# The RMS norm and three layer norms of a transformer tower, computed on every partition

## The chip, the cores and the metric

The kernel runs on all 8 cores of one Trainium2 chip. Every core computes 2 of the 16 images alone; nothing is exchanged. The metric is the device time of the slowest core in microseconds. The kernel before takes 68.07 us, the median of 3 runs (67.84 to 68.19).

## The reference, cut to what matters

```python
def _layernorm(x, axis=-1, eps=1e-05):
    m = jnp.mean(x, axis=axis, keepdims=True)
    v = jnp.var(x, axis=axis, keepdims=True)
    return (x - m) / jnp.sqrt(v + eps)

# _L0_attn_ref: differential attention over the 8 heads of each token
    a = attn1 - lam * attn2                       # (b, s, 8 heads, 32)
    rms = jax.lax.rsqrt(jnp.mean(a * a, axis=-1, keepdims=True) + EPS)
    a = a * rms * ln_w + ln_b
    a = a * (1.0 - LAMBDA_INIT)
    return a.reshape(b, s, E) @ Wo
# _L0_ffn_ref: x @ weight.T plus a pooled x @ disha
# _L1_attn_ref: causal attention, 16 heads of 16
# _L1_ffn_ref: top-1 of 4 experts (256 -> 1024, gelu, -> 256), residual, layer norm with gamma, beta

    h = _L0_tok_ref(x, ...)                       # 36 patches of 768 values -> 256, plus a class token
    h = jnp.concatenate([jnp.broadcast_to(cls_tok, ...), h], axis=1)        # 38 tokens an image
    h = h + _L0_attn_ref(_layernorm(h, axis=-1), ...)
    h = h + _L0_ffn_ref(_layernorm(h, axis=-1), ...)      # layer norm 1 below
    h = h + _L1_attn_ref(_layernorm(h, axis=-1), ...)     # layer norm 2 below
    h = h + _L1_ffn_ref(_layernorm(h, axis=-1), ...)      # layer norm 3 below
    return h
```

## The kernel before, in words

A core holds T = 76 tokens (2 images of 38) of E = 256 features. Behind the first attention the activations lie turned: features on the 128 partitions, in EC = 2 chunks, and the 76 tokens along the free dimension. The five engines run programs that are written out by hand, each in one fixed order, with a semaphore for every hand-over (`wait("name")` and `.then_inc(ev["name"], 1)`), so an instruction that waits holds up all that stands behind it on its engine. There is no scheduler. A `step(...)` on VectorE waits for its own instruction before the next one. All weights are fetched at the start by SyncE in one order.

The program is one long dependent chain: token embedding, first attention, its RMS norm, the output product (`wo0`), layer norm 1, the small FFN (`wf`), layer norm 2, second attention, its output product (`wo1`), layer norm 3 and the router, and then the expert FFN, in which all four experts' up products are accumulated for inputs masked by the router's choice (`xm`). Where TensorE has nothing to do `keep_warm(n)` gives it n products that nobody reads (L296).

A norm needs, for each token, a sum over the features, which lie on the partitions. Before, it goes like this (L321 to L326, L857, L1025):

- `variance`: the squares `sq` are the stationary matrix and a column of 1/256 moves through, so the variance comes out as one column, a token to a partition;
- VectorE adds the epsilon (L857, L869, L936); GpSimd takes the power -0.5 (`power`, L1025);
- `spread`: a product with that column, broadcast, as the stationary matrix and the identity moving lays the result out over all 128 partitions, tokens along the free dimension (L321), for VectorE to multiply with (L860 and L863, L877, L946).

The RMS norm before takes its root on ScalarE (L676) and its reciprocal on VectorE (L841) on 76 x 8 values, a head to a column; VectorE widens them to 256 columns (L842), TensorE turns them (L417), and VectorE multiplies (L848).

Two things around the norms matter below. ScalarE's functions come from tables: a switch between Exp, Sqrt and Gelu is an `ACT_TABLE_LOAD`, and the kernel calls each function once on a dummy ahead of its use to place it (L670, L678, L719). And VectorE centres the second output weights `wo1` (a sum, a scale and two subtractions: L867, L870, L872) while it would wait for layer norm 2.

## Time and profile before

| | |
|---|---|
| median of 3 runs | 68.07 us |
| profiled execution, slowest core | 68.0 us, span 66.2 us |
| TensorE products | 59.5 us, 90% of the span, x500 |
| VectorE | 31.8 us, 48%, x107 |
| ScalarE | 20.8 us, 31%, x59 |
| GpSimd | 14.8 us, 22%, x41 |
| `keep_warm` products (L296) | 13.4 us, x84 |
| expert FFN up products (L580) | 13.5 us, x112 |

Times below are of core 6, the slowest, from the start of its span. TensorE's busy share says little here: part of it is `keep_warm`, and an f32 product shows as two passes ("x4" for two products). What has to be read is, at each hand-over, which engine is late.

### The profile page before, as it was taken

The numbers are of one execution on the slowest core, as the hardware profiler recorded it, in microseconds if no ns is written. First come the engines' busy times: TensorE is split into PE (matmuls) and PEld (weight loads), VectorE is DVE, ScalarE is ACT, GpSimd is POOL, SyncE is SP. The second block draws the span as 40 slices with busy tenths as digits, with TensorE's granted clock in tenths as the row PEclk, the third lists the DMA queues.
The fourth block names the chain that finished last, engine by engine and source line by source line (L and its number), as shares of the span: only waits on it lengthen the run. The fifth ranks groups of instructions, "written<-read, shape, count | busy, mean of one in ns | idle before, by whom it ended". The sixth has DMA issues, their size and how long they took to land.

```text
span 66.2 us, 1305 instructions; the slowest of 8 cores (65.0 to 66.2 us)
## 1 busy us (share of the span) xinstructions
PE 59.5 (90%) x500; PEld 50.5 (76%) x500; DVE 31.8 (48%) x107; ACT 20.8 (31%) x59; POOL 14.8 (22%) x41
## 2 busy tenths in 40 slices
PE   4997988979999989999999999999999999999700
PEld 3663455649999975887877788999999999999500
DVE  1000009389048915207677889579799711000520
ACT  2400001416639939312412612832430111031200
POOL 6900006696202981030400400110000000000030
PEclk9999999999999999999999999999999999999999
DMA  0899999989999999996100000000000000000001
GB/s 0 250 228 185 281 280 349 297 309 280 318 351 351 356 361 317 337 361 243 59 5 0 5 0 0 0 10 0 0 0 0 0 0 0 10 0 0 0 0 50
DMA packets 2470, 9.26 MB, mean 140 GB/s; under 512 B 448, under 2 KB 800, under 8 KB 1696
## 3 DMA queue, kind: packets, MB, share of 16 engines
q1 hardware_dynamic: 2400, 9.11, 43.4%
q10 hardware_dynamic: 64, 0.06, 0.4%
q8 instruction: 4, 0.07, 0.4%
q14 instruction: 2, 0.02, 0.1%
HBM read 9.09 MB, written 0.08 MB: 139 GB/s over the span
## 4 chain that ended last, share of the span: by engine, by line
PE 39%; issue 31%; DMA 16%; SPq 4%; DVE 3%; POOL 2%; POOLq 1%; ACT 0%; DVEq 0%
DMA wqkv_sb<-in_wqkv 16%; PE psum L296 9%; PE psum L305 7%; PE psum L377 3%; PE psum L314 3%; PE psum L463 3%; POOL rstd L1025 2%; SPq L264 2%; PE psum L356 2%; PE psum L403 2%; PE psum L321 1%; SPq L267 1%; PE psum L386 1%; PE psum L505 1%; PE psum L472 1%
## 5 line engine op out<-in xcount | busy, mean ns | idle before, releaser
L296 PE MATMUL psum<-still 128*128 128x256 bf16 x84 | 13.4, 309 | 0.9 <-POOL still L1027 0.9
L580 PE MATMUL psum<-wide,w_sb 128*128 128x128 f32 x112 | 13.5, 275 | 0.0
L580 PEld LDWEIGHTS psum<-wide,w_sb 128*128 128x128 f32 x112 | 13.1, 192 | 0.0
L296 PEld LDWEIGHTS psum<-still 128*128 128x128 bf16 x84 | 9.0, 113 | 3.0 <-POOL still L1027 0.9
L1025 POOL TENSOR_TENSOR rstd<-var,expo 76x1 f32<-76x1 f32 (+2 forms) x5 | 3.0, 605 | 31.6 <-DVE var L1001 19.7
L775 DVE BATCH_NORM_STATS2 stats<-psum 76x6 f32<-76x256 f32 x1 | 0.4, 429 | 8.9 <-PE psum L336 8.9
L596 PE MATMUL psum<-wide,wo_sb 128*128 128x128 f32 x32 | 4.6, 282 | 0.0
L596 PEld LDWEIGHTS psum<-wide,wo_sb 128*128 128x128 f32 x32 | 4.0, 192 | 0.0
L336 PE MATMUL psum<-embed_sb 128*76 128x256 f32 x12 | 3.2, 392 | 0.9 <-DMA embed_sb<-in_embed 0.9
L731 ACT ACTIVATE wide<-up_b 128x76 f32<-128x76 f32 x6 | 1.5, 264 | 7.1 <-DVE up_b L962 7.1
L305 PE MATMUL psum<-wide,wl_sb 128*128 128x128 f32 x24 | 3.7, 287 | 0.0
L356 PE MATMUL psum<-wqkv_sb,hc0T 128*76 128x256 f32 x12 | 3.0, 387 | 0.6 <-DMA wqkv_sb<-in_wqkv 0.4
L336 PEld LDWEIGHTS psum<-embed_sb 128*76 128x76 f32 x12 | 1.7, 158 | 2.2 <-DMA embed_sb<-in_embed 1.8
L997 DVE TENSOR_TENSOR yc<-psum,xbo 128x76 f32<-128x76 f32 x2 | 0.5, 238 | 5.8 <-PE psum L596 5.8
L653 ACT ACTIVATE hc0T<-psum 128x76 f32<-128x76 f32 x2 | 0.4, 234 | 8.9 <-PE psum L347 8.9
L305 PEld LDWEIGHTS psum<-wide,wl_sb 128*128 128x128 f32 x24 | 3.1, 191 | 0.2
L356 PEld LDWEIGHTS psum<-wqkv_sb,hc0T 128*76 128x76 f32 x12 | 1.6, 146 | 1.7 <-DMA wqkv_sb<-in_wqkv 1.2
L1067 POOL TENSOR_TENSOR prodv<-amix,v 76x256 f32<-76x256 f32 x3 | 1.8, 626 | 4.1 <-DVE amix L821 4.1
L305 PE MATMUL psum<-wide,w_sb 128*128 128x128 f32 x16 | 2.6, 295 | 0.1
L962 DVE TENSOR_TENSOR up_b<-psum,b_tok 128x76 f32<-128x76 f32 x5 | 1.2, 234 | 3.1 <-PE psum L580 2.7
L305 PEld LDWEIGHTS psum<-wide,w_sb 128*128 128x128 f32 x16 | 2.1, 190 | 0.5 <-issue 0.5
L377 PE MATMUL psum<-prod,const_sb 76*76 76x64 f32 x32 | 2.3, 231 | 0.0
(201 smaller groups left out, 104.5 us busy)
## 6 DMA issues: line engine op xcount, KB each, us to landing
...
```

Of the source, the lines that this page charges most:

```text
L296: mm(o, still[:, :].to_broadcast([P, P]), still[:, :].to_broadcast([P, WARM]), start=not started, stop=not started, skip_group_check=True)
L305: last = mm(dst[j], w[:, c, j * P:(j + 1) * P], x[:, c, :], start=(c == 0), stop=(c == EC - 1))
L314: last = mm(bank[7][:, 0:TP], neg_row_means[:, c:c + 1].to_broadcast([P, P]), x(c), start=False, stop=(stop and c == EC - 1))
L336: last = mm(o, patches_sb[:, c, :], tok_w_sb[:, c, :], start=(c == 0), stop=(c == PC - 1))
L356: last = mm(o[0:T, 0:E], hc0T[:, c, :], wqkv_sb[:, i, c, :], start=(c == 0), stop=(c == EC - 1))
L377: last = mm(s0[:, 0], ident[0:T, 0:T], prod0[0:T, d].rearrange("p n m -> p (n m)"), start=(k == 0), stop=(k == D0 - 1))
L463: last = mm(value_rows[b], keys, wv1[:, c, :], start=(c == 0), stop=(c == EC - 1))
L580: last = mm(o, w1_sb[:, f, c * NX + e, :], xm[:, e, c, :], start=(e == 0 and c == 0), stop=(f < FB and e == NX - 1 and c == EC - 1))
L596: last = mm(bank[5 + j][:, 0:TP], wo2_sb[:, f, j * P:(j + 1) * P], hT[:, f, :], start=(f == 0), stop=(f == FC - 1))
L731: fn(hT[:, f, 0:T], x, ACT.Gelu).then_inc(ev["ff_ready"], 1)
L1025: return tt(dst, x, exponents, ALU.pow)
L1067: tt(prodv[0:T, m, :].rearrange("p (n e) -> p n e", n=H0), amix[0:T, :, m].unsqueeze(2).to_broadcast([T, H0, V0]), v0[0:T, m * V0:(m + 1) ...
```

## The change

Every norm is now computed broadcast. The stationary matrix is full (`mean_mat`, 128 x 128 of 1/256; for the RMS norm `blk_mat`, which GpSimd builds from `blk`) and the squares move through, so the variance of each token comes out on all 128 partitions, 76 tokens wide. ScalarE takes the root with the epsilon as its bias (`ln_eps`), VectorE the reciprocal. The additions of epsilon, GpSimd's three powers, the three `spread` products, the widening and the turning of the RMS norm are gone. The last layer norm (of the output) stays as it was.

The diff, cut to its core:

```diff
+            def variance_all(dst, sq):
+                for c in range(EC):
+                    last = mm(dst, mean_mat[:, :], sq(c), start=(c == 0), stop=(c == EC - 1))
+                return last
...
# TensorE, RMS norm
-            mm(bank[6][0:T, 0:H0], ident[0:T, 0:T], eps_n[0:T, :], start=True, stop=False, skip_group_check=True)
-            wait("sqv_ready")
-            for c in range(EC):
-                last = mm(bank[6][0:T, c * n:(c + 1) * n], sqv[:, c, :], blk[:, :], start=False, stop=(c == EC - 1),
-                          skip_group_check=True)
-            last.then_inc(ev["ms_done"], 1)
-            keep_warm(7)
-            wait("rms_wide_ready")
-            for c in range(EC):
-                nc.tensor.transpose(rms_out[c][:, 0:T], rms_wide[0:T, c * P:(c + 1) * P],
-                                    ident[0:T, 0:T]).then_inc(ev["rmsb_done"], 1)
-            keep_warm(4)
+            for c in range(EC):
+                mm(ms_out[c], eps_wide[0:T, c * P:(c + 1) * P], ident[0:T, 0:T], start=True, stop=False, is_transpose=True,
+                   skip_group_check=True)
+            wait("blk_ready")
+            for c in range(EC):
+                wait("sqv_ready", c + 1)
+                mm(ms_out[c], blk_mat[:, :], sqv[:, c, :], start=False, stop=True,
+                   skip_group_check=True).then_inc(ev["ms_done"], 1)
+            keep_warm(6)
...
# TensorE, layer norms 1 and 2
-            variance(bank[6][0:T, 16:17], sq1, T).then_inc(ev["var1_done"], 1)
+            variance_all(bank[6][:, 0:T], lambda c: sq1[:, c, :]).then_inc(ev["var1_done"], 1)
...
-            wait("rstd1_ready")
-            spread(bank[3][:, 0:TP], rstd1[0:T, :], ident[0:T, 0:TP]).then_inc(ev["r1b_done"], 1)
...
-            keep_warm(4)
             turned_product(halves(bank[2]), wq1, hc2T, js=(0,), ready="hc2_ready")
             wait("sq2_ready")
-            variance(bank[6][0:TH, 20:21], sq2, TH).then_inc(ev["var2_done"], 1)
+            variance_all(bank[6][:, 0:T], lambda c: sq2[:, c, :].rearrange("p (b k) -> p b k", b=GB)[:, :, 0:S]
+                         ).then_inc(ev["var2_done"], 1)
             turned_product(halves(bank[2]), wq1, hc2T, js=(1,)).then_inc(ev["q1_done"], 1)
             wait("xn1_ready")
+            wait("std2b_ready")
+            variance(bank[6][0:TH, 2 * P:2 * P + 1], sq2, TH).then_inc(ev["var2_done"], 1)
             turned_product(halves(bank[3]), wk1, hc2T, js=(0,))
-            wait("rstd2_ready")
-            spread(bank[6][:, 32:32 + T], rstd2[0:TH, :], both).then_inc(ev["r2b_done"], 1)
             turned_product(halves(bank[3]), wk1, hc2T, js=(1,)).then_inc(ev["k1_done"], 1)
...
# TensorE, layer norm 3
-                last = mm(bank[6][0:T, 16:17], sq3[:, c, :], mean_col[:, :], start=(c == 0), stop=(c == EC - 1))
+                last = mm(bank[6][:, 0:T], mean_mat[:, :], sq3[:, c, :], start=(c == 0), stop=(c == EC - 1))
...
-            wait("rstd3_ready")
-            spread(bank[6][:, 32:32 + TP], rstd3[0:T, :], ident[0:T, 0:TP]).then_inc(ev["r3b_done"], 1)
...
# VectorE
-            step(nc.vector.reciprocal(rms[0:T, :], ms[0:T, :]))
-            nc.vector.tensor_copy(rms_wide[0:T, :].rearrange("p (n e) -> p n e", n=H0), ...)
...
-                stt(out=attnT[:, c, 0:T], in0=aT_sb[:, c, :], scalar=lnwb_s[:, 0:1], in1=rms_out[c][:, 0:T],
+                step(nc.vector.reciprocal(rms[:, c, :], ms[:, c, :]))
+                stt(out=attnT[:, c, 0:T], in0=bank[4 + c][:, 0:T], scalar=lnwb_s[:, 0:1], in1=rms[:, c, :],
...
-            ts(var1[0:T, :], bank[6][0:T, 16:17], LN_EPS, None, ALU.add).then_inc(ev["var1_ready"], 1)
-            wait("r1b_done")
-            wait("ffn_copied")
-            step(tt(ffn_r[:, :, :], ffn_sb[:, :, :], over_chunks(bank[3][:, 0:T]), ALU.mult))
+            wait("std1_ready")
+            step(nc.vector.reciprocal(r1b[:, :], std1b[:, :]))
+            wait("ffn_done")
+            step(tt(ffn_r[:, :, :], chunks(bank[2]), over_chunks(r1b[:, :]), ALU.mult))
...
-            wait("r3b_done")
-            tt(xn3T[:, :, :], hc3T[:, :, :], over_chunks(bank[6][:, 32:32 + T]), ALU.mult).then_inc(ev["xn3_ready"], 1)
+            wait("std3_ready")
+            step(nc.vector.reciprocal(r3b[:, :], std3b[:, :]))
+            tt(xn3T[:, :, :], hc3T[:, :, :], over_chunks(r3b[:, :]), ALU.mult).then_inc(ev["xn3_ready"], 1)
...
# ScalarE
-            fn(sqv[:, :, :], a, ACT.Square).then_inc(ev["sqv_ready"], 1)
-            fn(aT_sb[:, :, :], a, ACT.Copy).then_inc(ev["aT_copied"], 1)
-            fn(ms[0:T, :], bank[6][0:T, 0:H0], ACT.Sqrt).then_inc(ev["ms_ready"], 1)
-            fn(junk[:, 0:1], still[:, 0:1], ACT.Exp)
+            for c in range(EC):
+                fn(sqv[:, c, :], bank[4 + c][:, 0:T], ACT.Square).then_inc(ev["sqv_ready"], 1)
+            for c in range(EC):
+                wait("ms_done", c + 1)
+                fn(ms[:, c, :], ms_out[c], ACT.Sqrt).then_inc(ev["ms_ready"], 1)
...
+            fn(std1b[:, :], bank[6][:, 0:T], ACT.Sqrt, bias=ln_eps[:, :]).then_inc(ev["std1_ready"], 1)
...
             fn(pT[:, PT0:PT1, :], turned[1][0:KR, :].rearrange("p (g n) -> p g n", g=PT1 - PT0),
                ACT.Copy).then_inc(ev["pt_act"], 1)
+            fn(junk[:, 0:1], still[:, 0:1], ACT.Sqrt)
...
+            fn(std3b[:, :], bank[6][:, 0:T], ACT.Sqrt, bias=ln_eps[:, :]).then_inc(ev["std3_ready"], 1)
```

On VectorE, at layer norm 2 and the second attention's scores, there stands before (`wl_sb` holds `wo1`; `rmask`, `km` and `prob` are the masked keys and the scores, `vb` the values, `pT` the turned probabilities):

```order
L867 TENSOR_REDUCE nm_o<-wl_sb 128x2
L869 TENSOR_SCALAR var<-psum 102x1
L870 TENSOR_SCALAR nm_o<-nm_o 128x2
L872 TENSOR_SCALAR wl_sb<-wl_sb,nm_o 128x256 x2
L877 TENSOR_TENSOR rmask<-psum,const_sb 128x304
L882 TENSOR_TENSOR km<-psum,rmask 128x304 x2
L890 TENSOR_REDUCE smx<-psum 128x8 x2
L893 TENSOR_TENSOR prob<-psum,smx 128x304 x2
L901 SCALAR_TENSOR_TENSOR vb<-psum,vscale,const_sb 114x5x48
L903 TENSOR_SCALAR vb<-psum,vscale 38x16
L907 COPY pT<-psum 114x256
```

and of the changed kernel, in the same place:

```order
L872 TENSOR_REDUCE nm_o<-wl_sb 128x2
L874 RECIPROCAL r2b<-std2b 128x76
L875 TENSOR_TENSOR rmask<-r2b,const_sb 128x304
L878 RECIPROCAL rstd<-std 102x1
L882 TENSOR_TENSOR km<-psum,rmask 128x304 x2
L890 TENSOR_REDUCE smx<-psum 128x8 x2
L893 TENSOR_TENSOR prob<-psum,smx 128x304 x2
L895 TENSOR_SCALAR nm_o<-nm_o 128x2
L897 TENSOR_SCALAR wl_sb<-wl_sb,nm_o 128x256 x2
L905 SCALAR_TENSOR_TENSOR vb<-psum,vscale,const_sb 114x5x48
L907 TENSOR_SCALAR vb<-psum,vscale 38x16
L911 COPY pT<-psum 114x256
```

The scaling and subtracting of `wo1`'s means has moved from ahead of `rmask` to between the scores (`prob`) and the values (`vb`).

On ScalarE, from the RMS norm to the router, there stands before:

```order
L673 ACTIVATE sqv<-psum 128x152
L674 ACTIVATE aT_sb<-psum 128x152
L676 ACTIVATE ms<-psum 76x8
L678 ACT_TABLE_LOAD
L678 ACTIVATE junk<-still 128x1
L681 ACTIVATE sq<-wide 128x76 x2
L683 ACTIVATE ffn_sb<-psum 128x152
```

and of the changed kernel, there and at its two new table loads:

```order
L671 ACTIVATE sqv<-psum 128x76 x2
L674 ACTIVATE ms<-psum 128x76 x2
L677 ACTIVATE sq<-wide 128x76 x2
L680 ACTIVATE std1b<-psum,ln_eps 128x76
...
L690 ACTIVATE hc2T_rep<-wide 128x228
L701 ACT_TABLE_LOAD
L701 ACTIVATE junk<-still 128x1
L704 ACTIVATE vscale<-psum 114x2
...
L715 ACTIVATE pT<-psum 114x256
L717 ACT_TABLE_LOAD
L717 ACTIVATE junk<-still 128x1
L720 ACTIVATE wide<-psum 128x76 x2
```

The load of the Exp table moves from behind the RMS norm's root to behind layer norm 2, and a load of the Sqrt table is added ahead of the copies of the turned attention output (L720 there, L713 before).

On TensorE, from layer norm 1 to layer norm 2's keys, there stands before (L305 are the weight products, L314 the running mean, L441 the causal mask):

```order
L326 MATMUL psum<-mean_col,sq 76x1 x2
L305 MATMUL psum<-wide,w_sb 128x128 x2
L314 MATMUL psum<-wide,nm_o 128x128 x2
L321 MATMUL psum<-const_sb,rstd 128x128
L441 MATMUL psum<-causal_b,rowsel_b 128x152 x4
L296 MATMUL psum<-still 128x256 x4
L305 MATMUL psum<-wide,wl_sb 128x128 x2
L326 MATMUL psum<-mean_col,sq 102x1 x2
L305 MATMUL psum<-wide,wl_sb 128x128 x4
L321 MATMUL psum<-const_sb,rstd 128x76
L305 MATMUL psum<-wide,wl_sb 128x128 x2
```

Of the last rows of that piece the changed kernel makes:

```order
L306 MATMUL psum<-wide,wl_sb 128x128 x2
L327 MATMUL psum<-sq,mean_mat 128x76 x2
L306 MATMUL psum<-wide,wl_sb 128x128 x2
L333 MATMUL psum<-mean_col,sq 102x1 x2
L306 MATMUL psum<-wide,wl_sb 128x128 x4
```

The `spread` product among the key products is gone; the old small variance, which is still needed as a column, now stands ahead of both.

## Rows read from the trace of the kernel before

**Rows 1.** The page: TensorE's granted clock in 40 equal slices.

```profile
PEclk9999999999999999999999999999999999999999
```

**Rows 2.** The chain that ended last: start us, us, what.

```profile
43.30 19.63 issue
```

**Rows 3.** Timeline of the RMS norm: start us, us, engine, line, operation, idle before.

```profile
23.98 0.30 ACT L673 ACTIVATE sqv<-psum 128x152 f32<-128x152 f32 x1 [0.88 <-PE psum L403]
24.80 0.17 ACT L676 ACTIVATE ms<-psum 76x8 f32<-76x8 f32 x1 [0.34 <-PE psum L411]
25.00 1.28 ACT L678 ACT_TABLE_LOAD   x1
25.01 0.20 DVE L841 RECIPROCAL rms<-ms 76x8 f32<-76x8 f32 x1 [1.56 <-ACT ms L676]
25.98 0.50 DVE L848 SCALAR_TENSOR_TENSOR wide<-aT_sb,lnwb_s,psum 128x76 f32<-128x76 f32 x2 [0.45 <-PE psum L417]
26.29 0.20 ACT L678 ACTIVATE junk<-still 128x1 f32<-128x1 bf16 x1
26.42 1.95 PE L305 MATMUL psum<-wide,w_sb 128*128 128x128 f32 x12
```

**Rows 4.** Timeline of layer norm 1.

```profile
28.20 0.41 PE L326 MATMUL psum<-mean_col,sq 128*76 128x1 f32 x4
28.72 0.15 DVE L857 TENSOR_SCALAR var<-psum 76x1 f32<-76x1 f32 x1 [0.90 <-PE psum L326]
29.02 0.55 POOL L1025 TENSOR_TENSOR rstd<-var,expo 76x1 f32<-76x1 f32 x1 [3.86 <-DVE var L857]
30.14 0.31 DVE L860 TENSOR_TENSOR ffn_r<-ffn_sb,psum 128x152 f32<-128x152 f32 x1 [1.27 <-PE psum L321]
```

**Rows 5.** Timeline of layer norm 2.

```profile
32.21 0.62 DVE L872 TENSOR_SCALAR wl_sb<-wl_sb,nm_o 128x256 f32<-128x256 f32 x2
32.91 0.44 PE L321 MATMUL psum<-const_sb,rstd 102*128 102x76 f32 x2
33.20 0.65 PE L305 MATMUL psum<-wide,wl_sb 128*128 128x128 f32 x4
33.40 0.47 DVE L877 TENSOR_TENSOR rmask<-psum,const_sb 128x304 f32<-128x304 f32 x1 [0.57 <-PE psum L321]
33.95 0.86 DVE L882 TENSOR_TENSOR km<-psum,rmask 128x304 f32<-128x304 f32 x2
```

**Rows 6.** Timeline between the scores and the turned attention output.

```profile
36.85 0.47 DVE L901 SCALAR_TENSOR_TENSOR vb<-psum,vscale,const_sb 114x240 f32<-114x240 f32 x1
37.53 0.42 DVE L907 COPY pT<-psum 114x256 f32<-114x256 f32 x1
38.10 1.19 PE L519 MATMUL psum<-vb,pT 114*64 114x51 f32 x24
39.88 0.23 ACT L713 ACTIVATE wide<-psum 128x76 f32<-128x76 f32 x1 [1.53 <-PE psum L527]
```

**Rows 7.** Timeline of the router and the first up products.

```profile
43.22 0.30 DVE L942 TENSOR_SCALAR oh_rows<-lcand,lmax 76x96 bf16<-76x96 f32 x1
43.88 0.31 DVE L946 TENSOR_TENSOR xn3T<-hc3T,psum 128x152 f32<-128x152 f32 x1 [0.35 <-PE psum L321]
44.78 1.44 PE L580 MATMUL psum<-wide,w_sb 128*128 128x128 f32 x11
```

**Rows 8.** Groups by form: line, engine, operation, shapes, count, busy us, mean ns, idle before.

```profile
L918 DVE RECIPROCAL rec<-psum 128x9 f32<-128x9 f32 x2 | 0.4, 220 | 0.1
L817 DVE RECIPROCAL inv<-sums 76x8 f32<-76x8 f32 x1 | 0.2, 199 | 0.0
L857 DVE TENSOR_SCALAR var<-psum 76x1 f32<-76x1 f32 x1 | 0.2, 153 | 0.9 <-PE psum L326 0.9
L780 DVE TENSOR_SCALAR var<-mean 76x1 f32<-76x1 f32 x1 | 0.1, 139 | 0.0
L666 ACT ACTIVATE psum<-psum,rstd 76x128 f32<-76x128 f32 x1 | 0.3, 333 | 1.7 <-DVE psum L814 1.7
```

104 lines of the change are left out of this document (51 added, 53 removed).

## The prediction

> **What bounds the kernel now.** I read the chain of waits first. From 43.3 us on it is one piece of 19.63 us in which TensorE issues without waiting [rows 2]: the expert FFN is bound by TensorE, and an edit ahead of it counts by what it does to the first up product, at 44.78 [rows 7]. So the norms have to be read one by one, in the timeline between 24 and 45 us, each time asking which engine's result comes last. The granted clock is at full speed in all slices [rows 1], that is 2.4 GHz, so durations can be carried over. At the RMS norm ScalarE, TensorE and VectorE take turns: squares at 23.98, root at 24.80, reciprocal at 25.01, the scaled attention ready at 26.48, first weight product at 26.42 [rows 3]. At layer norm 1 the variance product starts at 28.20, VectorE adds epsilon at 28.72, GpSimd starts at 29.02, VectorE has the spread result at 30.14 [rows 4]: 1.42 us of hand-overs. At layer norm 2 the same path gives `rmask` at 33.40, but `km` at 33.95 also needs the keys, and TensorE ends those at 33.85 [rows 5]. Lastly the groups by form give unit prices [rows 8].
>
> **The price on which it turns: a reciprocal 76 wide.** Before there is none. The two kinds that are there take 199 ns at 8 elements (SBUF source) and 220 ns at 9 (PSUM source). Operations of one element take 139 and 153 ns from the same sources [rows 8]. So the reciprocal of 8 costs 60 ns above a single element, that of 9 costs 67 ns: 60/7 = 8.6 and 67/8 = 8.4 ns for each further element. If that goes on, 76 elements take 139 + 75 x 8.4 = 0.77 us. The other end: the 60 ns are a fixed surcharge and further elements cost what they cost in a multiplication, (0.47 - 0.31)/152 = 1.05 ns (304 columns [rows 5], 152 [rows 7]), which gives 199 + 71 = 0.27 us. I take 0.77, since the two rows, with sources that differ by 14 ns, agree on the same slope; a flatter reading, fixed part 155 and 6 ns an element, gives 0.61. The Trainium skill (page "VectorE: DVE Perf Modes", section "First, the fixed hardware budget") says that the reciprocal is an iterative divide with a repeat count of 8; by that rule the long price holds, and without it one would lean to 0.27 and to a faster kernel.
>
> **RMS norm.** Removed: the copy, the widening, the turning (VectorE's second operand comes from 25.98). Added: two reciprocals of 76 and two multiplications in one row on VectorE, since each reciprocal is a `step` and stands between the two. Squares of one chunk take 0.23 us, as ScalarE's 76-wide copy from PSUM does [rows 6]: 24.21. Square to root was 24.80 - 24.28 = 0.52 with four passes; two wider passes, 0.45: root 24.66 to 24.89. VectorE starts 0.04 later, 24.93, and needs 2 x (0.77 + 0.29 + gaps of 0.03) = 2.2: 27.1, against 26.48. The output product's first chunk is over by then; what is left behind the second is 6 passes instead of the 8 that started at 26.42, at 0.12 to 0.13 us each (11 in 1.44 [rows 7]): 27.14 + 0.75 = 27.89 against 26.42 + 1.0 = 27.42. **+0.5 us** (with 0.27: -0.5; with 0.61: +0.2). `eps_wide` (256 instead of 8 columns, some 0.2 us more) and the copy of `blk_mat` lie in idle time of VectorE, whose wait ahead of 25.01 is 1.56 us [rows 3], and of GpSimd ahead of the first attention's products.
>
> **Layer norm 1.** Four passes of 76 columns for four of one column: 0.6 (0.65 for 128 columns [rows 5]) for 0.41, +0.2: the root starts at 28.92. It has a pointer as bias; the nearest row with a pointer is 333 ns at 128 columns [rows 8], for 76 I take 0.30. Reciprocal 29.26 to 30.03, multiplication at 30.07 instead of 30.14. **-0.1 us** (with 0.27: -0.5): root and reciprocal give back nearly all that GpSimd (0.55), the spread product and their hand-overs cost. The four `keep_warm` products that go stood in a wait and cost nothing.
>
> **Layer norm 2.** The path to `rmask` gets no longer. If it spends 1.42 us behind the variance, as at layer norm 1, it begins at 33.40 - 1.42 = 31.98; now it takes 0.1 for the wider variance, 0.3 for the root, 0.77 for the reciprocal and 0.1 of hand-overs, so `rmask` starts at 33.25 instead of 33.40. But `km` waits for the keys, whose end is set by TensorE: the spread product (0.44 with its tail [rows 5]) goes, the small variance of about the same length comes, and the wide one adds 0.1. With the small reciprocal of `rstd2` ahead of `km`: **+0.15 us**, whatever the reciprocal costs. The Exp table's load falls into ScalarE's wait ahead of `vscale`.
>
> **The centring of `wo1`.** Its scale (0.16) and two subtractions (0.62 [rows 5]), together 0.8 us, hid in the wait for `rmask`. Now they stand ahead of `vb`, on the path: `vb` would start at 36.85 + 0.8, and `pT`, which ended at 37.95 with TensorE's products starting at 38.10 [rows 6], ends at about 38.7, less a short gap. **+0.6 us** (0.45 to 0.65, as instructions overlap by a little). Of the 0.8 only the 0.15 of slack is hidden.
>
> **Table loads.** One more, ahead of the copies of the turned attention output. It starts behind ScalarE's own `pT` copy, which ended 1.53 us ahead of 39.88, at 38.35 [rows 6], takes 1.28 and 0.20 for the dummy (25.00 to 26.29, and the dummy at once behind it [rows 3]): 39.85, while its user started at 39.88 before [rows 6] and is due 0.6 later now. Hidden, **0**; but without the 0.6 it would be hardly hidden. The Trainium skill ("ScalarE: Activation LUTs", "What ACT_TABLE_LOAD costs") counts a drain of about 1.4 us with every switch; the row shows none, the next instruction starts 0.01 us after the load. By the page the sum would be 0.7 higher.
>
> **Layer norm 3.** The old path began 1.42 ahead of `xn3T`, at 42.46; with 0.2 for the wider variance and 0.3 for the root the latter is ready at 43.0 and hides behind the router's one-hot rows, whose last ends at 43.52 [rows 7]. Then the reciprocal, 0.77, so `xn3T` starts at 44.33 for 43.88, and the first masked input, which is as wide and takes another 0.31, is there at 45.0 (before, 44.5); TensorE, which drops a spread product and has wider variances (about 0), stood ready at 44.78 [rows 7]. **+0.2 us** (with 0.27: 0).
>
> **Sum.** 0.5 - 0.1 + 0.15 + 0.6 + 0.2 = +1.35 us on the profiled 68.0 us (its span 66.2): 69.35; that execution lies 0.07 below the median of the runs, 68.07, so I say **69.3 us**. The terms' own ends, reciprocal 0.61 and centring 0.45, give +0.2 - 0.25 + 0.15 + 0.45 + 0.05 = +0.6; half a dozen new hand-overs of 0.03 to 0.1 more than I count, on top of 1.35, give +1.9: 68.5 to 69.9.
>
> **Rivals.**
> - A reciprocal of 76 costs 0.27. For it: the multiplications' 1.05 ns an element. Against: the 60 and 67 ns above. Then -0.5 - 0.5 + 0.15 + 0.6 + 0 = -0.25, and if the centring costs 0.45 and the small variance nothing, -0.5: **67.6 us**, faster. 13%.
> - The clock. TensorE now waits for VectorE's reciprocals from about 25.4 to 27.1 with only two passes in between, and eleven `keep_warm` products there have become six and four later ones none; before, with them, the clock is full [rows 1]. If the chip grants 1.2 GHz for the passes of both layer norms' products, some 35 passes of 0.12 us take twice as long and a part of it is on the path: another 1.5 us, **70.8 us**. Against: no wait is longer than 1.1 us. 7%.
> - The drain of a table switch, which decides once ScalarE comes more than 0.6 us late to the turned output: **70.0 us**. 3%.
> - The gains and losses cancel: reciprocal near 0.5 with the centring half hidden, **68.1 us**. 9%.
>
> **How the numbers follow.** My forecast (68.5 to 69.9) has 68%, the rivals 13, 7, 3 and 9. A measurement of this kernel tells about 0.5% from no change, that is 67.73 to 68.41. Faster: the first rival, 0.14 with a little of the last. Within: the last, 0.08. Slower: the rest, 0.78. The range leaves out the first rival and the clock: 68.0 to 70.1.
>
> **What would show it.** In the changed kernel's profile: the 76-wide reciprocals' mean ns (about 770, above 600 at least); the scaled attention ready 0.6 us later than 26.48; the time from the first layer norm's variance product to `ffn_r` within 0.1 us of 1.94; `km` started by TensorE's keys, not by `rmask`; the products with the values starting 0.6 us later after the scores than before, behind VectorE's `pT`; ScalarE's Sqrt load over before the turned output; the first up product started by VectorE. I am wrong if the reciprocal costs near 300 ns, if the clock row shows a slice below full speed in mid-kernel, or if `vb` waits for something else that I have not seen, so that the centring is free.

## Result, and the profile after

The changed kernel takes **69.08 us**, the median of 4 runs (68.86 to 69.47), beside 68.13 us for the kernel before in the same series (4 runs, 67.84 to 68.32). The ratio is 1.0154, with a 95% interval of 1.0108 to 1.0201: slower by 0.95 us. The forecast was 69.3 us and slower by more than 0.5%. In some series below part of the executions was disturbed and took several per cent longer; the ratios leave those out and the medians do not, so go by the ratios.

The page of the changed kernel, of its slowest core:

```profile
span 67.7 us, 1288 instructions; the slowest of 8 cores (66.4 to 67.7 us)
PE 60.0 (89%) x487; PEld 51.4 (76%) x487; DVE 34.2 (51%) x109; ACT 23.3 (34%) x65; POOL 13.3 (20%) x39
PEclk9999999999999997579999999999999999999998
```

VectorE and ScalarE each do 2.4 and 2.5 us more, and GpSimd 1.5 us less. TensorE's row is the surprise: three slices in mid-kernel are below full speed, where the kernel before has none [rows 1]. This is core 5, in one execution, and it has to be kept apart from the change's own cost. The other seven cores have a granted clock of 1.00 from 22 to 34 us, so below I read core 2, whose clock is 1.00 throughout. To compare kernels, each time is counted from the start of the squares of the RMS norm, 23.98 before [rows 3] and 23.68 on core 2 of the changed kernel. So counted, the undisturbed cores of a kernel agree within 0.02 us at most milestones and within 0.03 at all, far better than two timed runs do.

| us behind the squares' start | before | changed | what has been added up to here |
|---|---|---|---|
| scaled attention ready | 2.50 | 2.92 | 0.42 |
| residual `hc1` (ahead of layer norm 1) | 3.84 | 4.18 | 0.34 |
| `ffn_r` starts | 6.16 | 6.39 | 0.23 |
| `rmask` starts | 9.42 | 9.34 | -0.08 |
| `km` starts | 9.97 | 10.32 | 0.35 |
| scores' subtraction `prob` starts | 11.97 | 12.31 | 0.34 |
| products with the values start | 14.12 | 15.13 | 1.01 |
| `hc3T` starts | 17.29 | 18.15 | 0.86 |
| `xn3T` starts | 19.90 | 21.06 | 1.16 |
| first up product starts | 20.80 | 21.78 | 0.98 |

The first up product is the last milestone that moves by much: from there to the end of the span it is 21.43 to 21.46 us on the cores of the kernel before and 21.48 to 21.52 on those of the changed one. So the change costs 0.98 us on an undisturbed core, and some 0.05 behind that. The medians give 0.95.

**RMS norm.** Timeline of the changed kernel, core 2 (start us, us, engine, line, operation, idle before):

```profile
23.68 0.36 ACT L671 ACTIVATE sqv<-psum 128x76 f32<-128x76 f32 x2 [0.88 <-PE psum L410]
24.50 0.46 ACT L674 ACTIVATE ms<-psum 128x76 f32<-128x76 f32 x2 [0.47 <-PE psum L420]
24.77 0.63 DVE L853 RECIPROCAL rms<-ms 128x76 f32<-128x76 f32 x1 [1.50 <-ACT ms L674]
25.43 0.30 DVE L854 SCALAR_TENSOR_TENSOR wide<-psum,lnwb_s,rms 128x76 f32<-128x76 f32 x1
25.65 0.62 DVE L853 RECIPROCAL rms<-ms 128x76 f32<-128x76 f32 x1
26.65 1.75 PE L306 MATMUL psum<-wide,w_sb 128*128 128x128 f32 x10 [0.31 <-DVE wide L854]
```

Squares to root takes 0.82 us, as it did before [rows 3]. Then the two reciprocals and two multiplications stand in one row on VectorE, 24.77 to 26.60, and TensorE waits for the last of them. A reciprocal of 76 takes 0.62 to 0.63 us.

**Layer norm 1**, same view: from the variance product to `ffn_r` 1.83 us, where it was 1.94 [rows 4].

```profile
28.24 0.64 PE L327 MATMUL psum<-sq,mean_mat 128*128 128x76 f32 x4
28.98 0.32 ACT L680 ACTIVATE std1b<-psum,ln_eps 128x76 f32<-128x76 f32 x1 [0.82 <-PE psum L327]
29.40 0.63 DVE L863 RECIPROCAL r1b<-std1b 128x76 f32<-128x76 f32 x1 [1.54 <-ACT std1b L680]
30.07 0.32 DVE L865 TENSOR_TENSOR ffn_r<-psum,r1b 128x152 f32<-128x152 f32 x1
```

**Layer norm 2.** `rmask` is early; `km` waits 0.43 us for the keys. On TensorE the small variance stands ahead of them, with no idle time shown (rows of TensorE and of VectorE, by start):

```profile
32.40 0.49 PE L333 MATMUL psum<-mean_col,sq 128*102 128x1 f32 x4
32.75 1.14 PE L306 MATMUL psum<-wide,wl_sb 128*128 128x128 f32 x8
33.02 0.48 DVE L875 TENSOR_TENSOR rmask<-r2b,const_sb 128x304 f32<-128x304 f32 x1
33.99 0.93 DVE L882 TENSOR_TENSOR km<-psum,rmask 128x304 f32<-128x304 f32 x2 [0.43 <-PE psum L306]
```

**The centring, and the table load behind it:**

```profile
35.99 0.85 DVE L893 TENSOR_TENSOR prob<-psum,smx 128x304 f32<-128x304 f32 x2
36.75 0.16 DVE L895 TENSOR_SCALAR nm_o<-nm_o 128x2 f32<-128x2 f32 x1
36.94 0.87 DVE L897 TENSOR_SCALAR wl_sb<-wl_sb,nm_o 128x256 f32<-128x256 f32 x2
37.74 0.46 DVE L905 SCALAR_TENSOR_TENSOR vb<-psum,vscale,const_sb 114x240 f32<-114x240 f32 x1
38.78 0.27 DVE L916 COPY pT<-psum 38x128 f32<-38x128 f32 x1
38.81 1.04 PE L519 MATMUL psum<-vb,pT 114*64 114x51 f32 x24 [0.58 <-DVE pT L911]
39.74 0.20 ACT L717 ACTIVATE junk<-still 128x1 f32<-128x1 bf16 x1
40.43 0.23 ACT L720 ACTIVATE wide<-psum 128x76 f32<-128x76 f32 x1 [0.49 <-PE psum L527]
```

`vb` starts 1.75 us behind the scores' subtraction; before it was 36.85 - 35.95 = 0.90. TensorE, which did not wait there before [rows 6], now waits 0.58 us for VectorE's `pT`. In return its products with the values take 1.04 instead of 1.19 us. The likely reason is that the turned copies are further on when it starts: VectorE's last one ends 0.24 us behind that start (39.05), and before it ended 0.57 behind (38.67, by the row below). ScalarE is ready at 39.94, 0.49 us ahead of the turned output: the added load is hidden. The row of the kernel before, core 6:

```profile
38.40 0.27 DVE L912 COPY pT<-psum 38x128 f32<-38x128 f32 x1
```

**Layer norm 3.** The reciprocal follows the one-hot rows at once, and TensorE's weight load then waits 0.2 us for the first masked input, in the row below. TensorE itself is ready at 45.38.

```profile
44.08 0.61 DVE L948 RECIPROCAL r3b<-std3b 128x76 f32<-128x76 f32 x1
44.73 0.32 DVE L949 TENSOR_TENSOR xn3T<-hc3T,r3b 128x152 f32<-128x152 f32 x1
45.45 0.63 PEld L578 LDWEIGHTS psum<-wide,w_sb 128*128 128x128 f32 x5 [0.22 <-DVE wide L953]
```

### The profile page after: what moved, and what is told of

The parts are those of the page before. It is cut to its first block, busy times and chain, and to the rows that moved or that the text cites. A ratio compares the mean times of both kernels' runs of the same rounds, so it can differ in the third digit from the quotient of the medians.

```text
span 67.7 us, 1288 instructions; the slowest of 8 cores (66.4 to 67.7 us)
## 1 busy us (share of the span) xinstructions
PE 60.0 (89%) x487; PEld 51.4 (76%) x487; DVE 34.2 (51%) x109; ACT 23.3 (34%) x65; POOL 13.3 (20%) x39
## 4 chain that ended last, share of the span: by engine, by line
issue 40%; PE 34%; DMA 10%; DVE 5%; ACT 3%; POOL 1%; SPq 1%; POOLq 1%; DVEq 0%; ACTq 0%
DMA embed_sb<-in_embed 10%; PE psum L297 7%; PE psum L306 7%; PE psum L363 4%; PE psum L384 3%; PE psum L327 2%; DVE rms L853 2%; PE psum L343 2%; PE psum L410 2%; PE psum L462 1%; PE psum L393 1%; SPq L265 1%; PE psum L471 1%; DVE r1b L863 1%; POOL vb L1091 1%
## 5 line engine op out<-in xcount | busy, mean ns | idle before, releaser
L578 PE MATMUL psum<-wide,w_sb 128*128 128x128 f32 x112 | 13.6, 276 | 0.1
L578 PEld LDWEIGHTS psum<-wide,w_sb 128*128 128x128 f32 x112 | 13.1, 192 | 0.2 <-DVE wide L953 0.2
L297 PE MATMUL psum<-still 128*128 128x256 bf16 x75 | 12.1, 313 | 0.9 <-POOL still L1030 0.9
L297 PEld LDWEIGHTS psum<-still 128*128 128x128 bf16 x75 | 8.2, 114 | 2.8 <-POOL still L1030 0.9
L1028 POOL TENSOR_TENSOR rstd<-var,expo 76x2 f32<-76x2 f32 (+1 forms) x2 | 1.3, 632 | 26.4 <-DVE var L1004 26.1
L306 PE MATMUL psum<-wide,w_sb 128*128 128x128 f32 x16 | 4.0, 400 | 0.8 <-DVE wide L854 0.8
L306 PEld LDWEIGHTS psum<-wide,w_sb 128*128 128x128 f32 x16 | 3.2, 283 | 1.5 <-issue 0.8
L1091 POOL TENSOR_TENSOR vb<-v,const_sb 114x240 f32<-114x240 f32 x1 | 0.6, 616 | 13.1 <-ACT v L709 13.1
```

The lines of the kernel that those rows point to most:

```text
L297: mm(o, still[:, :].to_broadcast([P, P]), still[:, :].to_broadcast([P, WARM]), start=not started, stop=not started, skip_group_check=True)
L306: last = mm(dst[j], w[:, c, j * P:(j + 1) * P], x[:, c, :], start=(c == 0), stop=(c == EC - 1))
L578: last = mm(o, w1_sb[:, f, c * NX + e, :], xm[:, e, c, :], start=(e == 0 and c == 0), stop=(f < FB and e == NX - 1 and c == EC - 1))
```

## The experiments

Times "behind the squares" are of undisturbed cores, as in the table above. In the expectations "up" is the start of a later group of up products (46.81 in the profile of before, 22.83 behind the squares), some 2.1 us behind the first one, and it moves with it.

### What the reciprocal costs by its width

```diff
+            for n in (1, 8, 16, 38, 76, 152):
+                step(nc.vector.reciprocal(b_out[:, 0:n], b_in[:, 0:n]))
+            wait("mean_done")
+            for n in (9, 76):
+                step(nc.vector.reciprocal(b_out[:, 0:n], bank[7][:, 0:n]))
+            step(tt(b_out[:, 0:76], b_in[:, 0:76], b_in[:, 76:152], ALU.mult))
```

(near the end of VectorE's program)

> The changed kernel with nine unused operations on VectorE while it waits for the last down products: reciprocals 1, 8, 16, 38, 76 and 152 wide from SBUF, 9 and 76 wide from PSUM, and one multiplication of 76. From the 199 ns at 8 and 623 at 76 I expect 149 + 6.24 ns an element: 155, 199, 249, 386, 623 and 1098. The price that the prediction used, 8.4 ns an element, would give 769 at 76 and 1400 at 152, a fixed surcharge 199 + 1.05 an element above 8. From PSUM about 15 ns more.

Measured, groups by form (line, engine, operation, shapes, count, busy us, mean ns):

```profile
L1002 DVE RECIPROCAL b_out<-b_in 128x152 f32<-128x152 f32 x1 | 1.1, 1103 | 0.0
L1002 DVE RECIPROCAL b_out<-b_in 128x76 f32<-128x76 f32 x1 | 0.6, 628 | 0.0
L1002 DVE RECIPROCAL b_out<-b_in 128x38 f32<-128x38 f32 x1 | 0.4, 391 | 0.0
L1002 DVE RECIPROCAL b_out<-b_in 128x8 f32<-128x8 f32 x1 | 0.2, 204 | 0.0
L1002 DVE RECIPROCAL b_out<-b_in 128x1 f32<-128x1 f32 x1 | 0.2, 155 | 0.0
L1008 DVE TENSOR_TENSOR b_out<-b_in 128x76 f32<-128x76 f32 x1 | 0.2, 241 | 0.0
```

From 38 to 76 elements it is (628 - 391)/38 = 6.24 ns an element, from 76 to 152 (1103 - 628)/76 = 6.25: a straight line, 149 + 6.25 n ns. A reciprocal of one element costs 155 ns, while my slope of 8.4 ns started from 139 ns, the price of another operation of one element. The 16 ns between the two, spread over 7 elements, are the whole error. From PSUM it is 4 ns more at 76 (632 ns) and about 15 at 9 (220, where the line gives 205). The Trainium skill ("VectorE: DVE Perf Modes", "First, the fixed hardware budget") describes the reciprocal as an iterative divide with a repeat count of 8; at the 0.96 GHz of the same page ("Specifications") that would be an estimated 8.3 ns an element. The rows say 6.25, which is six cycles, and they decide. What agrees is that the price grows steeply with the width, to 628 ns at 76 where a multiplication takes 241.

The run's time, 69.61 us (one run, before 68.07), is not the changed kernel's. The 3.8 us of added operations cost nothing, as they end 1.83 us ahead of the sums that VectorE waits for; but `km` stalls in this kernel, which is told of below, and the first up product comes at 22.13.

### The centring

Two kernels, one the mirror of the other. The first is the changed kernel with the centring back in the wait for layer norm 2:

```diff
             step(red(nm_o1[:, :], wo1, AX, ALU.add))
+            step(ts(nm_o1[:, :], nm_o1[:, :], -1.0 / E, None, ALU.mult))
+            for c in range(EC):
+                last = ts(wo1[:, c, :], wo1[:, c, :], nm_o1[:, c:c + 1], None, ALU.add)
+            last.then_inc(ev["wo1_ready"], 1)
...
                    rows_max[c].unsqueeze(3).to_broadcast([P, RG, HR, S]), ALU.subtract).then_inc(ev["s1_sub"], 1)
-            step(ts(nm_o1[:, :], nm_o1[:, :], -1.0 / E, None, ALU.mult))
-            for c in range(EC):
-                last = ts(wo1[:, c, :], wo1[:, c, :], nm_o1[:, c:c + 1], None, ALU.add)
-            last.then_inc(ev["wo1_ready"], 1)
```

> The changed kernel with one part undone: the scale and the two subtractions of wo1's means stand ahead of the wait for layer norm 2 on VectorE again. My account of the changed kernel's profile (an undisturbed core, from the squares of the RMS norm to the start of the products with the values: 15.13 us for 14.12 before, of which 0.68 arise between the scores and that start): those 0.68 us go, 0.16 of which the kernel gave back later, so the time falls by 0.5 to 0.65 us, to 68.4 to 68.6. In the trace the start of the products is bound by TensorE again, 14.45 after the squares. Rival (the values' mask waits for something else, the centring was free): within 0.1 us of 69.1.

The milestones: the products with the values start at 14.47 (expected 14.45) and the first up product at 21.27 instead of 21.78, -0.51. The time doesn't follow: the ratio is 1.0158 (1.0075 to 1.024), as large as the changed kernel's. Of the three executions in the ratio, two (69.73 and 69.77) have a single core with a mean clock of 0.975 and a span of 67.9 and 68.0 us, while most cores have about 66.6. The third, without such a core, took 69.16 us with a longest span of 67.4, which is also more than the 0.5 would leave. The median over all cores of those executions does follow: a span of 66.7 us where the kernel before has 66.2 in the same series, +0.5, while the changed kernel's further series, on another chip, has 66.9 beside 65.8, +1.1. The milestones and the median core confirm the 0.5; the slowest core, which makes the time, doesn't show it in three executions, and as a forecast of the time it was a miss.

The second is the kernel before with the same lines moved the other way:

```diff
             step(red(nm_o1[:, :], wo1, AX, ALU.add))
...
-            step(ts(nm_o1[:, :], nm_o1[:, :], -1.0 / E, None, ALU.mult))
-            for c in range(EC):
-                last = ts(wo1[:, c, :], wo1[:, c, :], nm_o1[:, c:c + 1], None, ALU.add)
-            last.then_inc(ev["wo1_ready"], 1)
...
                    rows_max[c].unsqueeze(3).to_broadcast([P, RG, HR, S]), ALU.subtract).then_inc(ev["s1_sub"], 1)
+            step(ts(nm_o1[:, :], nm_o1[:, :], -1.0 / E, None, ALU.mult))
+            for c in range(EC):
+                last = ts(wo1[:, c, :], wo1[:, c, :], nm_o1[:, c:c + 1], None, ALU.add)
+            last.then_inc(ev["wo1_ready"], 1)
```

> The kernel before with only that one part done: the centring behind the scores' subtraction. My account: +0.5 to +0.65 us, 68.6 to 68.8, since TensorE waits for pT; rmask does not start earlier by more than 0.05, as it waits for the spread product. Rival (part of the loss in the changed kernel comes from its other waits, not from the centring alone): under +0.3 us.

First up product at 21.35 instead of 20.80, +0.55, although `km` starts 0.12 earlier; ratio 1.008 (1.0042 to 1.0118), which is the same 0.55 us. TensorE gets the wait that the changed kernel has (timeline, core 0):

```profile
38.51 1.04 PE L519 MATMUL psum<-vb,pT 114*64 114x51 f32 x24 [0.78 <-DVE pT L907]
```

One expectation failed: `rmask` starts 0.13 earlier, not at most 0.05. GpSimd's power for layer norm 2 takes 0.56 us here, and 0.69 where the two subtractions of the centring run on VectorE beside it (core 0 of the kernel before, then of this one):

```profile
31.59 0.69 POOL L1025 TENSOR_TENSOR rstd<-var,expo 102x1 f32<-102x1 f32 x1 [2.61 <-DVE var L869]
31.88 0.56 POOL L1025 TENSOR_TENSOR rstd<-var,expo 102x1 f32<-102x1 f32 x1 [2.61 <-DVE var L869]
```

So the centring was not wholly free before either. Moved behind the scores it costs 0.5 to 0.6 us, half of the whole loss, and that has nothing to do with the way in which the norms are computed.

### The RMS norm as before

The changed kernel with the RMS norm of before (76 x 8 values, widened and turned) and all else as changed.

```diff
-                fn(ms[:, c, :], ms_out[c], ACT.Sqrt).then_inc(ev["ms_ready"], 1)
+            fn(ms[0:T, :], bank[6][0:T, 0:H0], ACT.Sqrt).then_inc(ev["ms_ready"], 1)
...
-                step(nc.vector.reciprocal(rms[:, c, :], ms[:, c, :]))
+            step(nc.vector.reciprocal(rms[0:T, :], ms[0:T, :]))
+            nc.vector.tensor_copy(rms_wide[0:T, :]..., rms[0:T, :].unsqueeze(2)...).then_inc(ev["rms_wide_ready"], 1)
```

> The changed kernel with the RMS norm of before, the three layer norms still broadcast. My account (two reciprocals of 0.62 us and two multiplications in a row on VectorE): the scaled attention is ready 2.50 us after the squares instead of 2.93, and the last sum hc1 3.84 instead of 4.18, so the time falls by 0.34 us, to 68.7 to 68.8. No core shows a clock below full speed between 20 and 40 us. Rival (the clock is what costs, the slowest core of an execution being one that loses 1.2 us to it): over 0.6 us less.

`hc1` is ready at 3.84 (-0.34) and `rmask` at 9.00 (-0.34), as the theory says. But `km` starts at 10.38 and the gain is gone: first up product at 21.78, ratio 1.0142 (1.0074 to 1.0211). The chain of waits, core 0 (start us, us, what), shows where:

```profile
32.87 1.01 PE psum L308 x8
...
33.93 0.45 issue
34.38 0.49 DVE km L892
```

The keys end at 33.88, and VectorE's row ahead, the small reciprocal, ended at 33.54. Nothing that the profile shows holds `km` back, and it starts 0.45 us late, on all 8 cores. The same instruction starts 0.46 us late in the run with the reciprocals of all widths, and in none of the other kernels. Both programs differ from the changed kernel's ahead of `km` (here the RMS norm, there one more memset), but so do others that don't stall. The fetching of VectorE's instructions is a guess, and the trace doesn't bear it out: a packet of 16 KB of the instruction queues starts 9.34 us behind the squares on core 0 of this kernel and 10.41 on core 3, with the stall in the same place on both, and one starts at 9.71 on core 0 of the changed kernel, without a stall. The cause stays open. The gain expected in the time was a miss.

### Layer norm 2: keys first

The changed kernel with the small variance behind the keys, its root and reciprocal later to match:

```diff
             wait("xn1_ready")
-            wait("std2b_ready")
-            variance(bank[6][0:TH, 2 * P:2 * P + 1], sq2, TH).then_inc(ev["var2_done"], 1)
             turned_product(halves(bank[3]), wk1, hc2T, js=(0,))
             turned_product(halves(bank[3]), wk1, hc2T, js=(1,)).then_inc(ev["k1_done"], 1)
+            wait("std2b_ready")
+            variance(bank[6][0:TH, 2 * P:2 * P + 1], sq2, TH).then_inc(ev["var2_done"], 1)
```

> The changed kernel with the small variance behind the keys on TensorE, and its root and reciprocal behind km. The keys then end 0.5 us earlier and km starts when rmask is ready: 9.34 + 0.47 = 9.85 after the squares instead of 10.32. The scores wait for TensorE's products with the values, which end no earlier: first up product within 0.1 us of 23.87. If km were what the scores wait for, it would be 0.4 us earlier.

`km` starts at 9.85 instead of 10.32, 0.5 us behind `rmask`, which sets it now. The first up product comes at 21.52, -0.26, and the one run took 68.79 us (before 68.07). I had expected less at the end: part of the 0.47 is lost again at the scores, but not nearly all. So in the changed kernel layer norm 2 cost its 0.12 by the queue on TensorE, not by its reciprocal, and there was 0.26 to be had.

### Layer norm 3 as before

```diff
-            step(nc.vector.reciprocal(r3b[:, :], std3b[:, :]))
-            tt(xn3T[:, :, :], hc3T[:, :, :], over_chunks(r3b[:, :]), ALU.mult).then_inc(ev["xn3_ready"], 1)
+            wait("r3b_done")
+            tt(xn3T[:, :, :], hc3T[:, :, :], over_chunks(bank[6][:, 32:32 + T]), ALU.mult).then_inc(ev["xn3_ready"], 1)
```

(with the column variance, GpSimd's power and the `spread` product of before)

> The changed kernel with layer norm 3 as before (column variance, GpSimd's power, spread). My account: xn3T 0.30 us earlier after hc3T than in the changed kernel (2.60 instead of 2.91), and the first up product 0.18 us earlier (5.54 behind hc3T instead of 5.71), which is what the reciprocal of 0.61 behind the router's rows costs. If layer norm 3 were free there, under 0.05.

`xn3T` starts 0.30 us earlier, the first up product 0.11 and the later group 0.17; 69.19 us in one run (before 68.12). VectorE has 0.3 us less to do, and two thirds of it wait for TensorE, which has the `spread` product again.

### Is the reciprocal on the path? Three for one at layer norm 1

```diff
             step(nc.vector.reciprocal(r1b[:, :], std1b[:, :]))
+            step(nc.vector.reciprocal(r1b[:, :], r1b[:, :]))
+            step(nc.vector.reciprocal(r1b[:, :], r1b[:, :]))
```

> The changed kernel with the reciprocal of layer norm 1 taken three times (it returns to the first value), a measure of the path: two more of 0.63 us with 0.03 between them. If the reciprocal is what comes last in layer norm 1, ffn_r and everything behind it up to the first up product is 1.3 us later (ffn_r 7.7 instead of 6.39 after the squares, up 25.2 instead of 23.87). If ScalarE or TensorE were last, less than that.

On the two cores with an undisturbed clock `ffn_r` starts 1.33 us later and the later group of up products 1.30: two more reciprocals (2 x 0.63) and their hand-overs, one for one on the path. The run took 72.86 us (before 68.07), since on the other six cores the clock fell. The page's clock row of core 2, and three stretches of it (from and to us, length, busy us of PE, PEld, DVE, ACT and POOL, granted clock, DMA share, GB/s):

```profile
PEclk9999999999999999996555999999999999999997
30.00:32.00 2.00, 0.32 (x3) 0.35 (x4) 1.90 (x7) 0.38 (x3) 0.00 (x0) 1.00 0.58 233
32.00:34.00 2.00, 2.00 (x14) 2.00 (x12) 0.94 (x2) 0.65 (x3) 0.00 (x0) 0.57 0.10 41
34.00:36.00 2.00, 2.00 (x12) 2.00 (x11) 0.83 (x3) 1.68 (x4) 0.00 (x0) 0.50 0.05 12
```

TensorE is busy for 0.32 of 2 us while VectorE takes its reciprocals (its wait is 1.95 us), then it is busy throughout, at half clock (0.50, that is 1.2 GHz). That was the rival of the forecast, made to happen. A wait of this kind is not enough by itself, though: core 1 has TensorE busy for only 0.16 of the same 2 us and keeps a clock of 1.00.

### Can filled waits keep the clock up?

The same fall, smaller, is in the changed kernel's profiled execution. Windows of core 5 of the changed kernel:

```profile
25.00:26.00 1.00, 0.46 (x2) 0.30 (x2) 0.96 (x3) 0.00 (x0) 0.00 (x0) 1.00 0.89 311
26.00:27.00 1.00, 0.82 (x4) 0.82 (x5) 0.17 (x2) 0.00 (x0) 0.00 (x0) 0.67 1.00 344
27.00:28.00 1.00, 1.00 (x6) 0.84 (x4) 0.43 (x2) 0.27 (x1) 0.00 (x0) 0.50 1.09 360
29.00:30.00 1.00, 1.00 (x7) 1.00 (x7) 0.00 (x0) 0.30 (x1) 0.00 (x0) 0.62 1.07 360
```

and of core 6 of the kernel before, the stretch with the reciprocal in it:

```profile
25.00:26.00 1.00, 0.98 (x10) 0.65 (x8) 0.51 (x3) 1.00 (x1) 0.15 (x1) 1.00 0.88 295
```

Core 3 of the changed kernel has the same wait and keeps its clock:

```profile
25.00:26.00 1.00, 0.46 (x2) 0.30 (x2) 0.96 (x3) 0.00 (x0) 0.00 (x0) 1.00 1.00 344
26.00:27.00 1.00, 0.94 (x6) 0.74 (x6) 0.24 (x2) 0.07 (x1) 0.00 (x0) 1.00 0.98 352
```

TensorE is busy for 0.46 of that microsecond instead of 0.98, on the core that falls and on one that doesn't alike. On core 5 the clock is at half from about 26.3 to 29.8 (0.67 and 0.62 are windows that are half clock in part). It reaches `ffn_r` 1.20 us behind its neighbours (7.59 behind the squares instead of 6.39) and stays 1.20 us behind to the end. The Trainium skill ("TensorE: Matmul & The Clock Gate", "What's actually happening") explains such a fall by a gate that passes half of the pulses once TensorE has been idle; the two levels of the rows, 1.00 and 0.50, agree. Of idleness the rows of core 5 show two waits ahead of the fall, of 0.52 and 0.32 us.

The experiment gives TensorE `keep_warm` products in these waits, 5 more ahead of the output product, 5 between its two halves and 4 ahead of layer norm 2's products:

```diff
-            keep_warm(6)
+            keep_warm(11)
             wait("wide_clear")
             for j in range(EC):
-                turned_product(wo_out, wo0, attnT, js=(j,), ready="attn_ready").then_inc(ev["wo_done"], 1)
+                for c in range(EC):
+                    if j == 0 and c == 1:
+                        keep_warm(5)
+                    wait("attn_ready", c + 1)
+                    last = mm(wo_out[j], wo0[:, c, j * P:(j + 1) * P], attnT[:, c, :], start=(c == 0), stop=(c == EC - 1))
+                last.then_inc(ev["wo_done"], 1)
...
+            keep_warm(4)
             pe.wait_ge(d_l1, 16)
```

> The changed kernel with more products that nobody reads in the waits that the reciprocals open on TensorE: 11 instead of 6 behind the sums of squares, 5 more ahead of the second chunk's output product, and 4 again ahead of layer norm 2. Nothing of the computation moves: first up product 23.9 us after the squares on a core at full clock, so the median span of the cores is as in the changed kernel (66.9). If the waits are what let the clock fall to half in mid-kernel (on one of eight cores in the changed kernel's profile, on six of eight with the three reciprocals), no core has a mean clock of 0.97 to 0.98 here, and the slowest core is under 67.5. If the clock falls by chance, it does so here too.

The waits are filled (TensorE is busy for the whole of the microsecond from 25 to 26 on cores 0, 3 and 6) and the milestones don't move (first up product 21.79). The ratio is 1.0139 (1.0107 to 1.017), and in 4 executions no core's mean clock is under 0.983. The changed kernel went along once more, on the same chip:

> The changed kernel itself beside it on the same chip. 1.015 times the kernel before, as measured. Under the theory of the waits some of its executions show one core with a mean clock near 0.975 and a span of 67.7 to 68.0; under chance as many as in the run with filled waits.

Ratio 1.0199 (1.012 to 1.0279). One of its 4 executions has two cores at 0.972, and takes 70.09 us; the others take 69.08 to 69.17. Both series together: 2 of 8 executions of the changed kernel with a fallen core, none of 4 with filled waits. The kernel with the centring early, whose waits ahead of layer norm 1 are the changed kernel's, had one in two of its three. That points the right way, but the executions are too few to prove that the filling helps.

Nor are fallen cores the changed kernel's alone. In the series with the centring, on another chip, 5 of 19 executions of the kernel before have a core with a mean clock of 0.951. Where such a core fell is shown by three kept profiles of that series, one of them the kernel before with the centring late: one core each is at half clock in the token embedding, far ahead of every norm (clock row of its core 4):

```profile
PEclk9999855579999999999999999999999999999999
```

TensorE had been busy on these three cores for 0.05, 0.13 and 0.23 of the 2 us ahead (6 to 8 us). So every fall in mid-program whose place is known stands behind a stretch in which TensorE waited, and not every such wait brings one. Where the cores with 0.975 fell, no profile shows.

### The other way to a broadcast root: ScalarE alone

With the logarithm, -0.5 times it, and the exponential, ScalarE gives 1/sqrt without VectorE. One table set holds both functions, and it is loaded once by hand, so the loads between that one and Gelu's go too. The centring is early in this kernel.

```diff
-            fn(std1b[:, :], bank[6][:, 0:T], ACT.Sqrt, bias=ln_eps[:, :]).then_inc(ev["std1_ready"], 1)
+            step(fn(std1b[:, :], bank[6][:, 0:T], ACT.Ln, bias=ln_eps[:, :]))
+            fn(r1b[:, :], std1b[:, :], ACT.Exp, scale=-0.5).then_inc(ev["std1_ready"], 1)
...
-            step(nc.vector.reciprocal(r1b[:, :], std1b[:, :]))
```

(likewise for the RMS norm and layer norms 2 and 3)

> The changed kernel with the centring early, and without reciprocals and roots in these norms: ScalarE computes exp(-0.5 * ln(x)) as two operations from one table set, so that only two table loads are left (one at the start, one ahead of Gelu). Per norm 0.32 + 0.27 us on ScalarE for 0.32 there and 0.62 on VectorE. My account, against the kernel before: RMS norm -0.5, layer norm 1 -0.4 to -0.5, layer norm 2 +0.1, layer norm 3 0 to -0.1: 67.1 to 67.5. If the reciprocals were not what is late in these norms, it would be no better than the run with the centring alone, 68.4 to 68.6.

Ratio 0.9929 (0.9898 to 0.996), first up product at 20.33: faster than both kernels, by less than I expected. The exponential takes 0.27 us where the reciprocal took 0.63:

```profile
L687 ACT ACTIVATE std1b<-psum,ln_eps 128x76 f32<-128x76 f32 x1 | 0.3, 323 | 0.8 <-PE psum L327 0.8
L688 ACT ACTIVATE r1b<-std1b 128x76 f32<-128x76 f32 x1 | 0.3, 266 | 0.0
```

`rmask` starts 1.62 us earlier than in the changed kernel, `km` only 0.89. What is late is TensorE, whose small variance waits for ScalarE, with the keys behind it (timeline, core 0):

```profile
31.01 0.65 PE L306 MATMUL psum<-wide,wl_sb 128*128 128x128 f32 x4
31.98 0.49 PE L333 MATMUL psum<-mean_col,sq 128*102 128x1 f32 x4 [0.31 <-ACT r2b L704]
32.33 1.14 PE L306 MATMUL psum<-wide,wl_sb 128*128 128x128 f32 x8
```

The next kernel has the keys first, by the edit shown above:

> The kernel with the exponential of the logarithm and the early centring, and now the small variance of layer norm 2 stands behind the keys on TensorE, so the keys do not wait for it. In the run before it, rmask was ready at 7.72 + 0.47 us after the squares, km started at 9.43 only, behind the keys, and TensorE had waited 0.31 us for the wide root ahead of the small variance. My account: the keys end 0.7 us earlier, but the scores come behind the products with the values on TensorE, which stand in one row with the small variance, so only the 0.31 us are won: first up product 22.0 instead of 22.36 after the squares; 67.3 to 67.7 where the kernel before gives 68.2 to 68.5. Rival (the scores wait for km and the whole order moves): up to 0.7 us less.

The median is **67.04 us**, the ratio 0.983 (0.9772 to 0.9888): the fastest version of all, 1.7% below the kernel before. The first up product comes at 19.60, 0.73 before that of the last kernel. I had expected about half of it. Twelve passes now run in one piece:

```profile
30.63 1.55 PE L306 MATMUL psum<-wide,wl_sb 128*128 128x128 f32 x12
32.01 0.44 PE L333 MATMUL psum<-mean_col,sq 128*102 128x1 f32 x4
```

They end 1.55 us behind their start, at 32.18. In the last kernel the same twelve passes went from 31.01 to 33.47, 2.46 us. Of the 0.91 more, 0.31 is the wait and 0.35 the small variance (31.98 to 32.33); the rest is that four passes and eight take 0.65 and 1.14 us apart, and 1.55 in one piece.

### Only what pays: layer norms 1 and 2

The changed kernel with the RMS norm and layer norm 3 as before, the centring early and the keys first: the four edits above in one kernel. Of the changed kernel's reciprocals two are left:

```diff
-                step(nc.vector.reciprocal(rms[:, c, :], ms[:, c, :]))
...
             step(nc.vector.reciprocal(r1b[:, :], std1b[:, :]))
...
             step(nc.vector.reciprocal(r2b[:, :], std2b[:, :]))
...
-            step(nc.vector.reciprocal(r3b[:, :], std3b[:, :]))
```

> Only layer norms 1 and 2 broadcast, with root and reciprocal; the RMS norm and layer norm 3 as before, the centring early, the small variance behind the keys. From the milestones of the runs so far: 3.84 to hc1 (as before), 7.89 from there to the scores' subtraction, 2.15 to the products with the values, 3.17 to hc3T, 5.53 to the first up product: 22.6 us after the squares, 0.2 to 0.3 less than before, 67.8 where before gives 68.07. If VectorE stalls for 0.45 us ahead of km, as in two of the runs, it is 0.1 to 0.2 more than before instead.

Ratio 0.9918 (0.9882 to 0.9954), first up product at 20.56, 0.24 us ahead of the kernel before and 1.22 ahead of the changed one. The four undone parts, measured one by one, were 0.51 (centring), 0.34 (RMS norm, at `rmask`), 0.26 (keys) and 0.11 (layer norm 3): 1.22 in sum. `km` doesn't stall in this kernel, and so the 0.34 of the RMS norm, which the stall had swallowed when it was tried alone, comes through. The time fell by more than the milestone: the ratio's interval begins at 0.31 us below the kernel before. The median span of all cores is 65.45 us beside 65.8, -0.35. What the difference of 0.1 to 0.3 us is isn't shown.

## Why the prediction was right, and where it was not

Taken from one milestone to the next on undisturbed cores:

| step | forecast | measured |
|---|---|---|
| RMS norm (to `hc1`) | +0.5 | +0.34 |
| layer norm 1 (to `ffn_r`) | -0.1 | -0.11 |
| layer norm 2 (to `km`) | +0.15 | +0.12 |
| centring (`prob` to the products with the values) | +0.6 | +0.67 |
| between them and `hc3T` | 0 | -0.15 |
| layer norm 3 (to the first up product) | +0.2 | +0.12 |
| sum | +1.35 | +0.98 |

The last digits are rounded; the sum is taken from the first and the last milestone. The forecast's own sum has a slip: the profiled 68.0 us lies 0.07 below the median, so 69.35 should have become 69.4 us and not 69.3. That 69.08 lies so near to 69.3 owes 0.1 us to the slip, and the direction and the place of the terms are better borne out than their sizes, which came to 0.37 us too much.

- **The price of a reciprocal is the step that failed.** I took 0.77 us; it is 0.62 to 0.63 (four in the kernel, and the row of widths). The 0.61 of the flatter reading was right. I let two slopes that agreed with each other decide, though both started from the price of another operation. In the sum this made the RMS norm, layer norm 1 and layer norm 3 too dear, by 0.30, 0.14 and up to 0.15 us. That the kernel is slower did not hang on it: half of the loss has nothing to do with this price, and 0.62 is nearer to 0.77 than to 0.27.
- **RMS norm.** Two reciprocals on the path were to give 0.30 less than I took. The measured term is only 0.16 lower, because another number of the step was wrong as well: I had the squares' first half speed up the hand-over to the root (0.68), and it took 0.82, as before. The scaled attention came 0.42 later, not 0.6.
- **Layer norm 1.** -0.11 against -0.1, by two errors that nearly cancel. The way from variance to `ffn_r` is 1.83 us, 0.11 below 1.94 where I had said within 0.1. Of its parts the reciprocal is 0.14 shorter than taken and the step from the root's start to the reciprocal's 0.08 longer (0.42 for 0.34).
- **Layer norm 2.** `km` is started by TensorE's keys and not by `rmask`, as forecast, and keys first gives that time back. That undoing it would help the end by 0.26 I had not seen.
- **The centring.** The mechanism and the place were right, the wait is at VectorE's `pT`. That 0.15 would come back in the products behind it (1.04 for 1.19) was not in the sum.
- **Table loads.** Free, as forecast; ScalarE was ready 0.49 us ahead of its data. No drain around a switch shows: the dummy of the added load starts at 39.74, behind a load that starts at 38.45 and takes 1.28.
- **Layer norm 3.** VectorE starts the first up product, as forecast; with a reciprocal of 0.61 for 0.77 the term is 0.12 and not 0.2. TensorE stands ready only 0.07 us earlier, so undoing this norm, which frees VectorE by 0.30, gives 0.11.
- **Of the rivals** the cheap reciprocal (0.27) and the cancelling of gains and losses fell. The fall of the clock, held for 7%, was half right: it does happen, to one core in some executions, in the profiled one behind just the wait that was named, and costs that core 1.20 us. It was thought of as a state of the kernel; but the seven other cores had the same wait and kept their clock, so it is an accident of single cores, for which the wait may be needed and is not enough. In the profiled execution it makes core 5 the slowest with a span of 67.7, where core 1 with 67.3 would be without it: 69.47 us, while the other three took 68.86 to 69.11. By my own line (wrong if the clock row shows a slice below full speed in mid-kernel) that part of the forecast failed.

Three things stay open: what makes `km` start 0.45 us late in two of the kernels, how often the clock falls with and without filled waits, and what decides which core it takes.
